# A masked attention layer: in every second group of four key tiles GpSimd adds the two pair sums itself, and one transfer takes them to the running total in place of two

**Trace summary.** One profiled execution on the slowest core, in us unless ns is written; L12 is line 12 of the kernel. 1 busy time (PEld: TensorE's weight loads), 2 busy tenths in 40 slices (PEclk: granted clock), 3 DMA queues, 4 the chain that ended last, 5 costly groups with the idle time before them and its releaser, 6 DMA issues. The chain is left out here.

```text
span 2960.1 us, 38111 instructions
## 1 busy us (share of the span) xinstructions
PE 2777.7 (94%) x12704; PEld 1828.6 (62%) x12704; DVE 2515.0 (85%) x3692; ACT 1720.9 (58%) x1877; POOL 1620.5 (55%) x999
## 2 busy tenths in 40 slices
PE   8999999999999999998999878999999999999997
PEld 6788787778887776766887644444444444444432
DVE  6989888888888897867898898989898888888967
ACT  5676666666666656565776412555555555555565
POOL 3555554555654444425565311767777777777730
PEclk9999999999999999999999977999999999999999
DMA  9999999889998877767998645999999999999951
GB/s 377 341 347 340 341 347 346 309 335 352 352 330 316 321 283 270 270 229 284 360 372 319 222 114 164 240 233 233 234 231 229 230 234 237 236 233 233 227 134 50
DMA packets 173867, 803.22 MB, mean 271 GB/s; under 512 B 18288, under 2 KB 24176, under 8 KB 108144
## 3 DMA queue, kind: packets, MB, share of 16 engines
q1 hardware_dynamic: 139296, 681.63, 64.7%
q0 software_dynamic: 32256, 117.45, 19.9%
q10 hardware_dynamic: 2128, 1.78, 0.2%
HBM read 674.96 MB, written 2.10 MB: 229 GB/s over the span
## 5 line engine op out<-in xcount | busy, mean ns | idle before, releaser
L576 DVE TENSOR_TENSOR adj_lo<-raw,adj_hi 128x2048 fp32r<-128x2048 f32 x512 | 1200.6, 2366 | 228.8 <-ACT adj_hi L377 222.1
L377 ACT ACTIVATE adj_hi<-raw 128x2048 fp32r<-128x2048 f32 x512 | 978.7, 1916 | 475.2 <-DMA raw<-adj_t_dram 301.5
L1035 ACT ACTIVATE E<-psum 128x512 f32<-128x512 f32 x1024 | 574.3, 596 | 499.6 <-PE psum L1152 371.4
L933 POOL TENSOR_TENSOR E_pair<-E 128x1024 f32<-128x1024 f32 x224 | 574.5, 2574 | 177.1 <-DVE mask_q L1265 137.8
L1286 DVE CUSTOM_DVE_ANT_0 masked<-psum,mask_q 128x512 bf16<-128x512 f32 x896 | 568.4, 685 | 71.7 <-PE psum L1115 69.8
L457 PE MATMUL psum<-adj_hi,x_hi 128*128 128x512 f32 x2048 | 588.6, 410 | 36.8 <-POOL x_lo L340 19.1
L1152 PE MATMUL psum<-Q,K 98*128 98x512 f32 x1024 | 569.0, 589 | 0.0
L464 PE MATMUL psum<-adj_lo,x_hi 128*128 128x512 f32 x2048 | 554.1, 393 | 12.2 <-DVE adj_lo L576 12.1
L460 PE MATMUL psum<-adj_hi,x_lo 128*128 128x512 f32 x2048 | 559.5, 396 | 4.1 <-issue 4.1
L457 PEld LDWEIGHTS psum<-adj_hi,x_hi 128*128 128x128 f32 x2048 | 387.1, 192 | 146.1 <-issue 42.6
L464 PEld LDWEIGHTS psum<-adj_lo,x_hi 128*128 128x128 f32 x2048 | 386.4, 189 | 101.3 <-DVE adj_lo L576 20.0
(11 more groups left out here) (157 smaller groups left out, 2092.2 us busy)
## 6 DMA issues: line engine op xcount, KB each, us to landing
raw<-adj_t_dram SPq DMA_DIRECT2D x448, 1024.0 KB, 6.8
E_sum<-E_pair POOLq DMA_DIRECT2D x224, 512.0 KB, 7.3
raw<-adj_dram SPq DMA_DIRECT2D x64, 1024.0 KB, 5.8
raw_q<-adj_dram SPq DMA_DIRECT2D x128, 512.0 KB, 6.4
raw_t<-adj_t_dram SPq DMA_DIRECT2D x128, 512.0 KB, 4.7
K<-E SPq DMA_DIRECT2D x96, 64.0 KB, 2.0
out_dram<-y SPq DMA_DIRECT2D x8, 256.0 KB, 2.3
w_sb<-weights_dram ACTq DMA_DIRECT2D x1, 960.0 KB, 9.2
```

Of the source, the lines that this page charges most:

```text
L377: act.activation(adj_hi[:, slot, :], raw[:, slot, :], ACT.Copy, **sums)\
L576: nc.vector.tensor_tensor(adj_lo[:, slot, :], raw[:, slot, :], adj_hi[:, slot, :].bitcast(F32), ALU.subtract)\
L933: pool.tensor_tensor(E_pair[:, q % 2, part_], E[:, q % 2, part_], E[:, 2 + q % 2, part_], ALU.add)\
L1035: act.activation(E[:, exp_slot(t), h * CHUNK:(h + 1) * CHUNK], bank(h % 2), ACT.Exp)\
```

**Timings so far.**

- median of 3 runs: 2963.74 us (2951.68 to 2964.72)
- the profiled execution: 2961.91 us, span 2960.1 us
- mean granted TensorE clock: 0.97
- PE busy: 2777.7 us (94%)
- DVE (VectorE) busy: 2515.0 us (85%)
- ACT (ScalarE) busy: 1720.9 us (58%)
- POOL (GpSimd) busy: 1620.5 us (55%)
- transfers `E_sum<-E_pair`: 224, 7.3 us from issue to landing (median)
- share of the chain that ended last: DMA `E_sum<-E_pair` 9%

**Computes.**

```python
attn = jnp.einsum('nhc,mhc->hnm', q, k) / np.float32(np.sqrt(C))
mask = adj == 0.0
neg = jnp.where(mask[None], -jnp.inf, attn)
m = jnp.max(neg, axis=-1, keepdims=True)
e = jnp.where(mask[None], 0.0, jnp.exp(neg - m_or_0))
denom = jnp.sum(e, axis=-1, keepdims=True)
alpha = e / jnp.where(denom == 0.0, 1.0, denom)
out = jnp.einsum('hnm,mhc->hnc', alpha, v)
```

**Patch.** In the pairs numbered 2, 3, 6, 7, 10, 11, 14 and 15 of a chunk (`combined`) the even pair's sum is no longer moved. When GpSimd has added the odd pair, it adds the even pair's buffer to it (`combine`, once for each half), and one transfer takes the result to `E_sum`. So a chunk has 12 transfers for each half in place of 16, and 8 more adds of 128x1024 on GpSimd. The last chunk is unchanged.

```diff
+        def combined(q):
+            return q // 2 % 2 == 1
+        MOVED = sum(1 for q in range(PAIRS) if not combined(q) or q % 2 == 1)
+        def transfers(c, q):
+            return MOVED * c + sum(1 for p in range(q + 1) if not combined(p) or p % 2 == 1)
+        COMBINED = PAIRS // 4
+        def combinations(c, q):
+            return COMBINED * c + sum(1 for p in range(q + 1) if combined(p) and p % 2 == 1)
...
                     pool.wait_ge(exp_done, HEADS * (NT * c + 2 * q + 1) + 2 * hp + 2)
-                    at_least(pool, sum_in[hp], 16 * (PAIRS * c + q - 1))
+                    at_least(pool, sum_in[hp], 16 * transfers(c, q - 2))
+                    at_least(pool, combination[hp], combinations(c, q - 1))
...
+                def combine(c, q, hp):
+                    part_ = slice(2 * hp * CHUNK, 2 * (hp + 1) * CHUNK)
+                    pool.wait_ge(pair_added, 2 * (PAIRS * c + q) + hp + 1)
+                    pool.tensor_tensor(E_pair[:, 1, part_], E_pair[:, 1, part_], E_pair[:, 0, part_], ALU.add)\
+                        .then_inc(combination[hp], 1)
...
-                        pool.wait_ge(sum_in[hp], 16 * (PAIRS * c + q))
+                        pool.wait_ge(sum_in[hp], 16 * transfers(c, q - 1))
+                        at_least(pool, combination[hp], combinations(c, q))
                         pool.dma_start(E_sum[:, part_], E_pair[:, q % 2, part_], accum_op=ALU.add)\
...
                             add_pair(c, q, hp)
-                            if q > 1:
+                            if q > 1 and combined(q) and q % 2 == 1:
+                                combine(c, q, hp)
+                            if q > 1 and (not combined(q) or q % 2 == 1):
                                 move_pair(c, q, hp)
...
-                            pe.wait_ge(sum_in[hp], 16 * PAIRS * (c + 1))
+                            pe.wait_ge(sum_in[hp], 16 * MOVED * (c + 1))
...
-                            dve.wait_ge(sum_in[hp], 16 * (PAIRS * (NC - 1) - 1))
+                            dve.wait_ge(combination[hp], COMBINED * (NC - 1))
```

More of the change, by code:

```diff
@@ L742, in graph_kernel @@
         counted = sem("counted")
+        combination = [sem(f"combination{s}") for s in range(2)]
         sums_read = sem("sums_read")
```

**Forecast.** TensorE and the chain of transfers into `E_sum` were taken to bind in turns. The sum -20 (shorter chain) + 13 (collisions reaching TensorE) + 2 (later last transfer) gave about 5 us less; forecast 2957 us, range 2932 to 2988.

**Effect.** Change in run time: +3.3%.

The kernel after takes 3059.9 us (3058.13 to 3063.41, 4 runs) against 2964.23 us (2951.68 to 2967.54, 4 runs): 96 us slower, a ratio of 1.0331 with a 95% interval of 1.0314 to 1.0349. The forecast was 2957 us with a range of 2932 to 2988.

A forecast was written before the change was run, and what follows sets the result against it.

The forecast's parts named there:

- the cost of the added work on GpSimd: On GpSimd: 8 more adds of 2568 ns a chunk, 20.5 us, less 8 issues of 0.9 us.
- transfers would stop binding: Transfers into `E_sum`: 12 in place of 16 need roughly 108 us of a 144 us chunk, so no longer bind.
- 15 to 24 us come back when the chain of transfers is shorter: Transfers into `E_sum`: some 30 binding links, each 0.5 to 0.8 us longer than TensorE's pace, are gained back.
- VectorE meets a busy GpSimd: VectorE's masks collide with GpSimd's work, 685 ns alone and up to 3196 ns: 30 to 50 us more over seven chunks.
- two more collisions in four pairs: On VectorE's masks: the expected number of added meetings with GpSimd, behind the 30 to 50 us over seven chunks.
- 10 to 15 us of it would reach TensorE: From VectorE, busy for 126 of 144 us, to TensorE: only this part of the 30 to 50 us passes on.
- The strongest slower way: VectorE lacks slack: nearly all 50 us of collisions come through, the chain returns only 20, 2990 us; chance of slower 0.28.
- ScalarE has the slack: After a combined odd pair of about 12.8 us on GpSimd, the next pair starts late, which ScalarE can absorb.
- the last transfer of a chunk comes later at a cost of 0 to 7 us: At the chunk's end, close to `count`: the last transfer is issued later, costing 0 to 7 us.

**Why the prediction was wrong.**

The main cause, outright: eight more GpSimd instructions of 2.5 us in each chunk of 512 queries make GpSimd late, and its adds then run while VectorE wants to make masks and normalise. VectorE's instruction ends only after the add. VectorE's busy time in a chunk rose from 124.3 to 139.9 us, by 15.6 us, and the chunk from 144.4 to 159.1 us, by 14.7 us. With GpSimd's adds replaced by waits that touch no data, in a version of the kernel after whose ScalarE waits for no slot, the time fell from 3052.8 to 2908.0 us, and the two kinds of masks (mask_t and mask_q) and the copy of the negated row maxima (`spread`) were back at 0.69, 0.69 and 0.17 us, from 1.13, 1.14 and 1.91 us in the kernel after. GpSimd was still slow there in the pairs with the extra work (5.5 us for a half against 6.65), so being late costs little by itself; as it was somewhat less late, that part is strongly supported and not measured alone.

- **Right: the cost of the added work on GpSimd, and that transfers would stop binding.** The forecast gave 2568 ns for each of eight adds, and they took 2498 ns. The transfers' share of the chain that ended last fell from 9% to 1%.
- **Wrong: that 15 to 24 us come back when the chain of transfers is shorter.** With the fewer transfers alone and no added work the kernel took 2959.1 us against 2961.6 (ratio 0.9986, 0.9971 to 1.0002). The forecast took 30 links of the transfers' chain at 0.5 to 0.8 us each above TensorE's pace. Its own paces do not give that difference: TensorE's was 9.0 us for a pair of tiles and the transfers' 8.7 to 9.1 (the three starts it shows lie 9.08 and 8.22 us apart), and a whole chunk of 144.4 us is 9.0 us for each of its 16 pairs. With fewer transfers TensorE's share of the chain rose from 16% to 31% in their place, and GpSimd waited 162.8 us for masks where it had waited 118 us for transfers.
- **Right in kind, far too small: VectorE meets a busy GpSimd.** The forecast said 30 to 50 us more on VectorE over seven chunks. VectorE's busy time grew by 15.6 us a chunk, 109 over seven. The forecast counted masks only, and these alone came near it: 54 us over six chunks (mask_q 40.4, mask_t 13.2), some 62 over seven. The final normalisation (y, 27 us), `spread` (16) and the mixing before the normalisation (att, 9) grew as much again and stood at nothing in the sum. The forecast's two more collisions in four pairs, with its 30 to 50 us, come to under 1 us each; of 94 mask_q in six chunks 17 were held up, by 2.5 us on average, against 1 of 93 before. mask_q follows mask_t directly, and GpSimd gets in between: in one stretch mask_t starts at 2179.41, an add at 2180.24, and mask_q, begun at 2180.02, ends only at 2183.43.
- **Wrong, and the costliest step: that 10 to 15 us of it would reach TensorE.** It reasoned that VectorE, busy for 126 of 144 us, could absorb most. From the kernel before to the kernel after, 15.6 us more of busy time made the chunk 14.7 us longer, and the idle time stayed (20.1 and 19.2 us). In all seven profiled kernels VectorE keeps 16 to 25 us of idle time in a chunk of 136 to 159 us. Most of it is waits inside the exchange with TensorE and ScalarE and not room: in the kernel before, over six chunks, 56.4 us for scores, 20.4 us before mask_t and 26.0 us for ScalarE's part of the queries, some 17 us a chunk. The strongest slower way that the forecast named, all 50 us coming through and 2990 us, was the right path. It had under half of the 109 us that came, and it still set against them 20 us that did not come back.
- **Right: ScalarE has the slack.** With ScalarE's waits for GpSimd taken out of both kernels the difference was still 91 us (3052.8 and 2961.5), against 96 with them.
- **Right: the last transfer of a chunk comes later at a cost of 0 to 7 us.** In the kernel after TensorE waits for a transfer before it sums `E_sum` over its rows once, for 1.3 us.
- **A slip without weight:** the terms add up to 5 us less than before, 2959 us, and the forecast was put at 2957.

What a collision looks like agrees with the Trainium skill, page "SBUF — State Buffer", section "Who interferes with whom": a VectorE instruction in a two-port mode contends with GpSimd, one with two inputs in SBUF contends with a GpSimd instruction that reads SBUF, and whichever issues first keeps the shared ports for its whole instruction. By that rule VectorE's most frequent instruction here (`masked`), with one of its two inputs in PSUM, should not wait, and the trace agrees: 685 ns before and 683 ns after. On who goes first the records are less clear: the mask_q above starts 0.22 us ahead of the add and is yet the one that is held up, and in another place mask_t ended only after two adds in a row.

The combining add need not collide itself. With the fewer transfers and, in its place, a pause 0.4 us longer that touches no data, the kernel took 3062.7 us. The only adds of that size that GpSimd had there were the pair adds, pushed back by the pause, and mask_t took 1227 ns, mask_q 911 and y 1060: out of their former places in time, they met VectorE.

Part of the way by which VectorE's delay becomes time is TensorE's clock. TensorE's granted clock in 1980 to 2850 us was 0.94 in the kernel after and 0.99 before, with the same 12704 matmuls in the whole program. Worked out for a chunk as for VectorE, TensorE was busy for 136.2 us and idle for 8.2 before, and busy for 143.9 and idle for 15.2 after. So of the 14.7 us about half is TensorE standing still for longer, and half is the same work taking longer at the lower clock. One place where the clock fell: in the kernel after TensorE was busy for only 2.00 us of the 4 from 2200 us on, with a granted clock of 0.73, and in the next 4 us the clock was 0.50, the lower of its two levels.

The clock also qualifies that the fewer transfers gave nothing back. With them alone TensorE was idle for at most 6.8 us a chunk (some of its matmuls are missing from that trace) against 8.2, but its clock was 0.96, its matmuls of scores took 598 ns against 589, and the chunk came to 145.3 us: the shorter waits and the slower matmuls cancelled.

Left open: why the clock was lower. That it follows from TensorE's stalls is read from the order of events and was not tested by a run of its own, and the total of the stalls doesn't explain it, as with the fewer transfers alone they were shorter and the clock lower than before.

**What to carry to other kernels.**

Where GpSimd and VectorE both work on SBUF and waits keep them apart, GpSimd's room is the gap between those VectorE instructions that wait for it and not its idle share: here it was busy for 55% of the program and 73% of these chunks (636.65 of 870 us), and 20 us more in a chunk of 144 cost 15. Before giving an engine work to relieve another, run the relief alone without the added work; here that run would have shown at once that there was nothing to win. And an engine's idle time that consists of waits inside a round trip is no room: added busy time is to be counted nearly in full here (15.6 us more gave 14.7). The reverse is not sure. With fewer transfers alone VectorE was busy for 3.4 us less in a chunk and the chunk was no shorter, and in the kernel after without slot waits, leaving out GpSimd's adds took 32.7 us of busy time from a chunk and shortened it by 23.6.

**What the runs showed that I had not expected.**

- VectorE can wait through more than one GpSimd instruction. In one place of the kernel after, mask_t waited from 2288.60 until both of two adds in a row had ended (2292.18), 4.13 us in all; the longest mask_t of that kernel took 5274 ns and the longest `spread`, 128x4 elements, 4753 ns, more than one add of 2559 ns. The line's own view of these two:

```profile
L1286 DVE TENSOR_SCALAR mask_t<-raw_t x97: 678/693/5274, 1969.0 to 2929.3; 128x1024 bf16<-128x1024 f32 x97
```

```profile
L1364 DVE SCALAR_TENSOR_TENSOR spread<-row_max x24: 166/1334/4753, 2006.9 to 2922.2; 128x4 fp32r<-128x4 f32 x24
```

- The kernel before pays for this too. The version without any GpSimd adds, which also leaves out the denominators' sums, took 2908.0 us against 2962.7 for the kernel before. As an estimate from these two, some 55 us of the original time lie in such meetings; the two differ in the transfers and in the slot waits as well, but the fewer transfers alone gave 2959.1 against 2961.6 us, and the kernel before without slot waits 2961.5 against 2958.7.
- A chain of 30 semaphore increments with waits on them, put in place of the combining add, held GpSimd for about 3.2 us (3.54 less the usual 0.37 before an issue), about 0.11 us a link, and makes a pause that touches no data.
